# Attention layers of a graph network: maxima behind each mask, weight products in pieces, second logits behind two tiles

### What does this kernel compute?

```python
x = x + _L0_ffn_ref(_layernorm(x)[None], ...)[0]       # two experts for each node
x = x + _L1_gnn_ref(_layernorm(x), edge_index, ...)
x = x + _L1_ffn_ref(_layernorm(x)[None], ...)[0]

def gat_conv(x, src, dst, W, a_src, a_dst, bias):      # H = 4 heads, C = 256
    h = (x @ W).reshape(n, H, C)
    al_s = jnp.einsum('nhc,hc->nh', h, a_src)
    al_d = jnp.einsum('nhc,hc->nh', h, a_dst)
    e = leaky_relu(al_s[src] + al_d[dst], 0.2)
    emax = segment_max(e, dst)
    w = jnp.exp(e - emax[dst])
    alpha = w / segment_sum(w, dst)[dst]
    return segment_sum(h[src] * alpha[:, :, None], dst).reshape(n, H * C) + bias
h = relu(gat_conv(h0, src, dst, W1, a_src1, a_dst1, b1))   # W1: 512 x 1024
h = relu(gat_conv(h, src, dst, W2, a_src2, a_dst2, b2))    # W2: 1024 x 1024
return h @ Wfc + bfc
```

### What does the change do?

VectorE: the products with W1 are taken one block of 128 rows at a time, each after the sums of two tiles of expert rows (four blocks, five pairs of tiles). In the first layer the four maxima of a tile follow that tile's mask; in the second they stay a block of their own. The waits for the bias vector and for the store of the mask go to the eleventh chunk. SyncE: the two attention vectors are loaded ahead of W1, the bias after the broadcasts of `seen`, and the mask is stored behind the broadcasts of `drow` and `srow`. TensorE and ScalarE: in the second layer the logits come after the first two projected tiles, and their small transpositions after the third.

```diff
             def vectors(k, asv, adv):
                 sp.dma_start(asv, ...)
                 sp.dma_start(adv, ...)
-                sp.dma_start(gb, a[f"L1_gnn_b{k + 1}"].partition_broadcast(P)).then_inc(s_ga, 16)
             sp.wait_ge(s_y, T0)
+            vectors(0, *early)
             sp.dma_start(W1, ...)
-            vectors(0, *early)
...
                     sp.dma_start(seen[k][h], flat[h].partition_broadcast(P)).then_inc(s_srow[h], 16)
-                if k == 0:
-                    sp.wait_ge(s_mask, NT)
-                    sp.dma_start(mask_d, RO[:, 0:NT * NP]).then_inc(s_maskd, 16)
+                sp.dma_start(gb, a[f"L1_gnn_b{k + 1}"].partition_broadcast(P)).then_inc(s_ga, 16)
...
                 if k == 0:
+                    sp.wait_ge(s_mask, NT)
+                    sp.dma_start(mask_d, RO[:, 0:NT * NP]).then_inc(s_maskd, 16)
                     sp.dma_start(W2, ...)
# ScalarE
-                act.wait_ge(s_alt, k + 1)
-                for q, (t0, w) in enumerate(CHUNKS):
-                    last = act.copy(alrows[:, t0:t0 + w], bank(4 + q, w)[0:2 * H, :])
-                last.then_inc(s_als, 1)
                 for n in range(NT):
+                    if n == (0, 2)[k]:
+                        act.wait_ge(s_alt, k + 1)
+                        for q, (t0, w) in enumerate(CHUNKS):
+                            last = act.copy(alrows[:, t0:t0 + w], bank(4 + q, w)[0:2 * H, :])
+                        last.then_inc(s_als, 1)
# TensorE
-                pe.wait_ge(s_wa, wa0 + k + 1)
-                for q, (t0, w) in enumerate(CHUNKS):
-                    for c in range((4, 8)[k]):
-                        last = mmul(bank(4 + q, w)[0:2 * H, :], WA[:, c, :], xTg[:, c, t0:t0 + w], ...)
-                last.then_inc(s_alt, 1)
                 for n in range(NT):
+                    if n == (0, 2)[k]:
+                        pe.wait_ge(s_wa, wa0 + k + 1)
+                        for q, (t0, w) in enumerate(CHUNKS):
+                            for c in range((4, 8)[k]):
+                                last = mmul(bank(4 + q, w)[0:2 * H, :], WA[:, c, :], xTg[:, c, t0:t0 + w], ...)
+                        last.then_inc(s_alt, 1)
...
-                    if n == 0:
+                    if n == (0, 2)[k]:
                         pe.wait_ge(s_als, k + 1)
# VectorE
-            def attend(k, w, *vecs):
-                dve.wait_ge(s_ga, 48 * (k + 1))
+            def attend(k, blocks, w, *vecs):
+                dve.wait_ge(s_ga, 48 * k + 32)
                 dve.wait_ge(s_gw, 16 * (k + 1))
-                for c in range((4, 8)[k]):
+                for c in blocks:
...
-                dve.sem_inc(s_wa, 1)
-            attend(0, W1, *early)
             for j in range(NT // 2):
                 dve.wait_ge(s_yg[j], 64)
...
+                if j < 4:
+                    attend(0, (j,), W1, *early)
+            dve.sem_inc(s_wa, 1)
...
+            def largest(k, n, hd):
+                u = (hd, n)[k] % 2
+                do(v.tensor_tensor_reduce(masked[u], mask[:, n, :], seen[k][hd], 1.0, -2.0 * BIG, ALU.add, ALU.max,
+                                          accum_out=Mn[:, hd, n:n + 1]))
+                S.all_but(1)
...
                         v.tensor_scalar(mask[:, n, :], counts[:, n, :], 0.0, -BIG, ALU.is_equal, ALU.mult).then_inc(s_mask, 1)
                         if n == 0:
                             columns(0)
-                    dve.wait_ge(s_proj, NT * 3 + 1)
-                    do(v.memset(hx4[:, :, :, C:C + 1], 1.0))
-                    dve.wait_ge(s_mask, NT)
+                            dve.wait_ge(s_proj, NT * 3 + 1)
+                            do(v.memset(hx4[:, :, :, C:C + 1], 1.0))
+                        dve.wait_ge(s_mask, n + 1)
+                        for hd in range(H):
+                            if n == 0:
+                                dve.wait_ge(s_srow[hd], 16)
+                            largest(k, n, hd)
                 else:
-                    attend(1, W2, asv, adv)
+                    attend(1, range(8), W2, asv, adv)
+                    dve.sem_inc(s_wa, 1)
                     columns(1)
                     dve.wait_ge(s_maskd, 32)
+                    for hd in range(H):
+                        dve.wait_ge(s_srow[hd], 32)
+                        for n in range(NT):
+                            largest(k, n, hd)
                 dve.wait_ge(s_alk, alk0 + k + 1)
-                for hd in range(H):
-                    dve.wait_ge(s_srow[hd], 16 * (k + 1))
-                    for n in range(NT):
-                        do(v.tensor_tensor_reduce(masked[n % 2], mask[:, n, :], seen[k][hd], ...))
-                        S.all_but(1)
...
-                if k == 0:
-                    dve.wait_ge(s_maskd, 16)
...
+                    if c == 10:
+                        dve.wait_ge(s_ga, 48 * (k + 1))
+                        if k == 0:
+                            dve.wait_ge(s_maskd, 16)
```

More of the change, by code:

```diff
@@ L1232, in _ @@
                 pe.wait_ge(s_tpc, 5 * NT + 2 * NT * k)
-                pe.wait_ge(s_wa, wa0 + k + 1)
-                for q, (t0, w) in enumerate(CHUNKS):
-                    for c in range((4, 8)[k]):
-                        last = mmul(bank(4 + q, w)[0:2 * H, :], WA[:, c, :], xTg[:, c, t0:t0 + w], start=(c == 0), stop=(c == (4, 8)[k] - 1))
-                last.then_inc(s_alt, 1)
-                for n in range(NT):
+                for n in range(NT):
+                    if n == (0, 2)[k]:
+                        pe.wait_ge(s_wa, wa0 + k + 1)
+                        for q, (t0, w) in enumerate(CHUNKS):
+                            for c in range((4, 8)[k]):
+                                last = mmul(bank(4 + q, w)[0:2 * H, :], WA[:, c, :], xTg[:, c, t0:t0 + w], start=(c == 0), stop=(c == (4, 8)[k] - 1))
+                        last.then_inc(s_alt, 1)
                     if n >= 2:
@@ L1883, in _ @@
                             columns(0)
-                    dve.wait_ge(s_proj, NT * 3 + 1)
-                    do(v.memset(hx4[:, :, :, C:C + 1], 1.0))
-                    dve.wait_ge(s_mask, NT)
-                else:
-                    attend(1, W2, asv, adv)
+                            dve.wait_ge(s_proj, NT * 3 + 1)
[5 more added lines that the diff above has]
+                            largest(k, n, hd)
+                else:
+                    attend(1, range(8), W2, asv, adv)
+                    dve.sem_inc(s_wa, 1)
                     columns(1)
                     dve.wait_ge(s_maskd, 32)
+                    for hd in range(H):
+                        dve.wait_ge(s_srow[hd], 32)
+                        for n in range(NT):
+                            largest(k, n, hd)
                 dve.wait_ge(s_alk, alk0 + k + 1)
-                for hd in range(H):
-                    dve.wait_ge(s_srow[hd], 16 * (k + 1))
-                    for n in range(NT):
-                        do(v.tensor_tensor_reduce(masked[n % 2], mask[:, n, :], seen[k][hd], 1.0, -2.0 * BIG, ALU.add, ALU.max,
-                                                  accum_out=Mn[:, hd, n:n + 1]))
-                        S.all_but(1)
                 settle()
```

### Where does the old version spend its time?

How to read it: one execution, slowest core, us unless ns; L and a number is a source line. 1 busy time by engine, 2 the same in 40 slices (tenths; PEclk the granted TensorE clock), 3 DMA queues, 4 the chain that set the end, 5 groups by cost and what they waited for, 6 DMA issues and landing times.

```text
span 3835.2 us, 43752 instructions
## 1 busy us (share of the span) xinstructions
PE 3206.3 (84%) x12789; PEld 1792.5 (47%) x12913; DVE 2300.4 (60%) x5390; ACT 1115.0 (29%) x2609; POOL 912.0 (24%) x1300
## 2 busy tenths in 40 slices
PE   4658699967999788999369999958399798997998
PEld 2224266643566434666234444424266346653444
DVE  6889899967999769998600000032766526633333
ACT  0558244420444302444101111103266106630000
POOL 4730366611666215664020000020000000000000
PEclk9989899988999889999689999979699999996999
DMA  3010444512444214444378788841300201000001
GB/s 81 3 36 2 126 134 134 130 48 75 134 133 132 81 47 124 132 133 101 114 269 318 298 320 312 304 172 60 129 1 1 79 11 67 1 31 25 22 33 38
DMA packets 143874, 420.65 MB, mean 110 GB/s; under 512 B 17813, under 2 KB 22572, under 8 KB 142901
## 3 DMA queue, kind: packets, MB, share of 16 engines
q1 hardware_dynamic: 93301, 262.69, 18.7%
q0 software_dynamic: 50224, 152.22, 14.7%
q10 hardware_dynamic: 144, 3.28, 0.2%
HBM read 387.91 MB, written 30.09 MB: 109 GB/s over the span
## 4 chain that ended last, share of the span: by engine, by line
PE 47%; DVE 8%; ACT 2%; issue 1%; DMA 1%; POOL 1%; SPq 0%; DVEq 0%; POOLq 0%; ACTq 0%; PEldq 0%
PE PS L1188 10%; PE PS L1278 6%; PE PS L1244 5%; PE PS L1204 5%; PE PS L1049 4%; PE PS L1315 4%; PE PS L1322 4%; PE PS L1015 3%; ACT RB L964 2%; PE PS L1288 2%; DVE RB L1920 2%; DVE RO L1914 1%; PE PS L1016 1%; DVE RO L1850 1%; PE PS L1162 1%
## 5 line engine op out<-in xcount | busy, mean ns | idle before, releaser
L728 POOL DMA_INDIRECT XRT<-xl_d,idxr x423 | 412.4, 975 | 181.7 <-issue 115.8
L1278 PE MATMUL PS<-RA,RB 128*128 128x257 f32 x1600 | 399.9, 395 | 58.7 <-DVE RB L1920 54.3
L1015 PE MATMUL PS<-XRT,RO 128*128 x1518 | 421.5, 384 | 24.9 <-DVE RW L1495 8.9
L1049 PE MATMUL PS<-XRT,RW 128*128 128x257 f32 x1692 | 411.6, 384 | 22.1 <-DVE RA L1532 19.4
L1278 PEld LDWEIGHTS PS<-RA,RB 128*128 128x128 f32 x1600 | 288.1, 191 | 170.8 <-DVE RB L1920 99.7
L1049 PEld LDWEIGHTS PS<-XRT,RW 128*128 128x128 f32 x1692 | 314.5, 190 | 88.5 <-issue 17.6
L1498 DVE SCALAR_TENSOR_TENSOR RW<-RW,RB 128x512 f32<-128x512 f32 x528 | 342.4, 685 | 0.0
L1495 DVE TENSOR_TENSOR RW<-PS,XRT 128x512 f32<-128x512 f32 x423 | 281.2, 686 | 14.0 <-PE PS L1016 2.4
L1824 DVE TENSOR_TENSOR RA<-XRT,PS 128x512 f32<-128x512 f32 x54 | 37.1, 687 | 415.3 <-ACT XRT L898 415.3
L1532 DVE SCALAR_TENSOR_TENSOR RA<-RA,first,PS 128x514 f32 x264 | 197.5, 748 | 63.4 <-PE PS L1049 62.9
L1015 PEld LDWEIGHTS PS<-XRT,RO 128*128 128x128 bf16 x1584 | 144.3, 98 | 183.8 <-issue 22.2
(11 more groups left out here) (345 smaller groups left out, 4792.8 us busy)
## 6 DMA issues: line engine op xcount, KB each, us to landing
XRT<-in_L_ffn_w_down SPq DMA_DIRECT2D x27, 2048.0 KB, 12.0
RW<-in_L_ffn_w_gate SPq DMA_DIRECT2D x14, 2048.0 KB, 8.5
RW<-in_L_ffn_w_up SPq DMA_DIRECT2D x14, 2048.0 KB, 13.2
RA<-in_L_ffn_w_gate SPq DMA_DIRECT2D x13, 2048.0 KB, 8.6
RA<-in_L_ffn_w_up SPq DMA_DIRECT2D x13, 2048.0 KB, 13.2
XRT<-m_d SPq DMA_DIRECT2D x16, 640.0 KB, 8.9
RW<-in_L_ffn_W SPq DMA_DIRECT2D x16, 512.0 KB, 4.7
xl_d<-RA SPq DMA_DIRECT2D x6, 1290.0 KB, 6.2
```

What stands on the lines that cost most here:

```text
L728: pool.indirect_dma_start(ring[u % (2 * SLOTS)], None, table, bass.IndirectOffsetOnAxis(ap=index, axis=0)).then_inc(s_g[c % SLOTS], 16)
L1015: mmul(b, onehots(i, t, 1), xr3f[:, bass.ds(n * (3 * D) + part * D, D)], start=(part == 0), stop=False)
L1049: last = mmul(bank(5 + half, HS), wring[:, t % 4, :], ring[t % (2 * SLOTS)][:, HS * half:HS * half + HS], start=(j == 0), stop=(j == 1))
L1278: last = mmul(bank(4 * (g % 2) + j, C + 1), wts[c % 3][:, j * P:j * P + P], hx4[:, s, h, :], start=(s == 0), stop=(s == NT - 1))
```

### How long did it take before?

| | before |
|---|---|
| median of 3 runs (lowest to highest) | 3837.59 us (3835.28 to 3838.4) |
| the profiled execution's own time | 3837.03 us |
| its span in the profile | 3835.2 us |
| granted TensorE clock, mean | 0.932 |
| TensorE matmuls (PE), busy | 3206.3 us, 84% |
| VectorE (DVE), busy | 2300.4 us, 60% |
| ScalarE (ACT), busy | 1115.0 us, 29% |
| GpSimd (POOL), busy | 912.0 us, 24% |
| the chain that ended last, by engine | PE 47%, DVE 8%, ACT 2%, issue 1%, DMA 1%, POOL 1% |

### What happened to the run time?

Faster: a run takes 1.7% less time than it did.

| | before | after |
|---|---|---|
| median (lowest to highest), 4 runs each | 3837.99 us (3835.28 to 3839.83) | 3771.98 us (3770.92 to 3774.49) |
| ratio to before, 95% interval | | 0.9829 (0.9812 to 0.9847) |
| span of the profiled execution | 3835.2 us | 3772.7 us |
| TensorE matmuls, busy | 3206.3 us, 84% | 3221.0 us, 85% |
| granted TensorE clock, mean | 0.932 | 0.939 |

The kernel became 66.0 us faster, 1.7%. (TensorE's busy time is not lower because some matmul records are missing before: 1518 of one group, against 1584 after.)

What follows compares the result with a forecast made beforehand. TensorE, whose matmuls carry the chain of waits, has nothing to do in three gaps. Closing them gives 7 + 43.5 + 17 = 67.5 us, so 3770 us, range 3760 to 3783 us.

Steps and rivals of the forecast that it cites:

- the main term: First layer: maxima placed behind each mask let their transposition start at about 2697.5, not 2740.9: minus 43.5 us.
- the first term: Before the first attention layer: VectorE's sums and products start at 2555 to 2556, ending near 2582: minus 7 us.
- the third term: Second layer: two projected tiles, 28 us, fill TensorE's wait for the products with W2: minus 17.0 us.
- The slack: Second layer: with later logits the maxima would end near 3105, wanted at 3116, so they still fit.
- The strongest way to the other side: Moved mask store and W2's load collide with the broadcasts, stalling the product loop over 70 us: about 3845 us; slower 0.01.
- What the forecast called likelier: Of the three TensorE gaps, one closes only in part; likelier than the stall, no size or chance of its own.

### Why was the prediction right?

The forecast was 3770 us, as 7 + 43.5 + 17 us taken from 3837.6 us; measured were 3771.98 us. The direction, the main term and the third were right, the first term was twice too large. That the sum came within 2 us is in part luck: the stages in the profile moved by 64.8 us and not 67.5, the third term was right in size only because a term that the forecast left out made up for another (the slower clock behind a gap, below), and the medians differ by 1.2 us more than the stages.

**Main cause: the maxima of the first layer.** Of the 66.0 us, 44 us come from one part: the 40 maxima (56.5 us of VectorE) no longer stand between the end of TensorE's projection and the weighted products. The forecast was 43.5 us, reckoned from when ScalarE's last copies would let TensorE go on. In the profile the stretch from the logits to the transposed maxima shrank from 134.3 to 90.7 us, by 43.6 us. With only this part undone the kernel took 3815.98 us, 44.0 us more, and TensorE idled 44.9 us again; with only this part done, the kernel before took 3793.98 us instead of 3838.23 us, 44.3 us less. The reason that it fits was right too: a mask and four maxima take 6.2 us and masks came 8 us apart, so VectorE caught up in spite of the late broadcasts and was done 7 us before TensorE wanted the result. It is not 56.5 us, because 13 us of the maxima had run beside the last projected tile before (2683.1 to 2696.1).

**The second layer's logits.** Forecast 17.0 us, the idle time of TensorE while VectorE multiplies W2 with the vectors. The stage, from the last transposed outputs to the first weighted product, shrank by 17.5 us, of which the gap gave 16.2 us (17.0 to 0.8) and the faster logits 1.7 us. With the logits put back ahead of the tiles the time was 16.4 us longer. Its trace shows two parts: the gap, now 15.6 us wide since the products with W2 no longer wait for the bias (VectorE sat idle 6.6 us for it before and 5.2 us for the second vector after), and 2.3 us by which the logits were slower behind it. The forecast did not count the clock: in the kernel before, the granted clock was at a mean of 0.64 in the first 4.8 us behind the 17 us gap, and the logits took 19.07 us, against 17.35 us at 1.00. About 0.3 us were lost again in the last wait (10.2 before, 10.5 us after, ahead of the first product), too little to read from two traces. The slack was judged right: the maxima were ready 10.8 us ahead, forecast 11 us.

**The first stage: cause right, start wrong, half the size.** The forecast said that VectorE was held by the bias vector, which its products do not need, that in pieces sums and products would start when the first gathers land, near 2555 to 2556, and run without a pause, and that this gives 7 us. The stage, from the last copy of the experts to the layer norm, gave 3.7 us in the profile and 3.5 us in the time: with all of it put back the kernel took 3775.48 us. That the bias held VectorE was right: with the products in one block, but the loads as changed and the bias not waited for, the kernel took 3771.61 us, as with the pieces. So the gain is the dropped wait; the pieces gave 1.5 us in one trace and nothing in the medians. VectorE's 25.8 us of work are the same in either order, and W1 lands nearly when the fourth gather does (idle time 15.5 us in one block, against 13.7 us in pieces).

What failed is the start. The first sums need four gathers; the fourth was issued only at 2551.9 before, and it lands 7.6 us after its issue while W1's 2 MB are under way. With W1 held back it landed after 3.6 us, so the traffic beside it is shown to be the reason. That puts the start at 2559.4 on the clock of before, 3.4 to 4.4 us later than forecast. But the late gathers are not the whole of it: the products need W1 and both vectors, and the forecast gave these no landing time. Before, the second vector landed at 2561.0 (13.8 us after its issue at 2547.21), so no product could have started at 2556. After, W1 landed at 2564.3 and the first piece followed at 2564.7: with this order of loads, sums that started sooner would have gained some 0.4 us at most, an estimate from these two times. The run with W1 held back bears that out: its sums started 4.0 us sooner, its first piece then waited 9.8 us for W1, and the kernel took 3776.15 us, 4.2 us more.

**What did not happen.** The strongest way to the other side, that the mask's store and W2's load stall the product loop, did not come: the first product followed the transposition after 12.2 us (12.4 before), and the loop to the end of the layer took 218.0 us, against 218.1 us. What the forecast called likelier, that one gap closes only in part, is what the first stage did. The whole moved as 43.6 + 17.5 + 3.7 = 64.8 us in the stages, and 66.0 us in the medians; the remaining 1.2 us are less than the runs of one kernel differ by (3.6 us).

### What carries over to other kernels?

Work that needs all of a loop's results is often a sum of parts that each need one: if a part fits into the period of the loop that the bottleneck engine runs (here 6.2 us in 8.0 us), put it there, and the gain is the idle time of the bottleneck engine, not the length of the work moved. A gap of TensorE can be filled with work that doesn't need the missing input; count the slower clock behind the gap as well (here 1.7 to 2.3 us). Ahead of splitting work into pieces, ask what its start waits for: a wait for a load that the work doesn't use cost more here than the order of the work. Take the landing of every input from a trace with the same traffic beside it: here a start that was judged by the gathers alone came 3.4 to 4.4 us late, and the weights would have held it nearly as long.

### What did the runs show of the hardware that was not expected?

An indirect gather of 128 rows of 2 KB landed 3.6 us after its issue when the two vectors had all but landed, and after 7.6 us with W1's 2 MB under way. W1 itself landed after 14.0 to 14.8 us behind the two vectors and 12.4 us beside the gathers alone, but after 9.2 us when it was issued first, as before; the two vectors then took 11.8 and 13.8 us, and 4.6 and 6.2 us when they went first. The order of issue moved the delay from one load to the other: the last of the three landed 16.0 us after the start of the last copy before, and 16.1 to 16.9 us with the new order. The logits of the second layer took 19.07 us behind 17.0 us of idle time and 19.69 us behind 15.6 us; how much of the slow level falls on the matmuls behind a gap is not read from the gap's length alone in these two traces.
